# Attention and mixture of experts on eight cores: routing weights of the last three expert pairs through HBM instead of selection matmuls

## The edit

The weights of pairs 5, 6 and 7 no longer come through TensorE. VectorE writes the plain float32 weights into columns 32 to 47 of `comb_hl` as well, so the transposes put them into partitions 32 to 47 of the routing bank. ScalarE copies these 16 rows to SBUF (`comb_rows`) ahead of `comb_t`; SP stores them to HBM, waits until they are there, and reads each of six rows back repeated over 64 partitions, into one tile for each pair (`comb_b`). For these pairs `silu` is written back into its gate bank, VectorE multiplies it by `comb_b` first (`weighted_silu`) and by the up bank then (`closed`). The gate of pair 7 takes bank 5 in place of bank 6. `select_of` 5, 6 and 7 are gone.

```diff
+SELECTED = 5
+ROWS = 2 * E
...
-        ps_gate = [bank[1], bank[6]]
+        ps_gate = [bank[1], bank[6], bank[1], bank[6], bank[1], bank[6], bank[1], bank[5]]
...
+            sp.wait_ge(s["comb_rows_set"], 1)
+            sp.dma_start(rows_dram[:, :], comb_rows[ROWS:ROWS + E, :]).then_inc(s["rows_out"], 16)
+            sp.wait_ge(s["rows_out"], 16)
+            for c in range(SELECTED, PAIRS):
+                for e in range(2):
+                    sp.dma_start(comb_b[c][e * H:(e + 1) * H, :],
+                                 rows_dram[2 * c + e:2 * c + e + 1, :].broadcast_to([H, OWN])).then_inc(spread_in[c], 16)
...
-                nc.scalar.activation(silu[c][:], ps_gate[c % 2][:], ACT.Silu).then_inc(s["silu_set"], 1)
+                to = silu[c] if c < SELECTED else ps_gate[c]
+                nc.scalar.activation(to[:], ps_gate[c][:], ACT.Silu).then_inc(s["silu_set"], 1)
...
             act.wait_ge(s["comb_ps"], 1)
+            nc.scalar.copy(comb_rows[ROWS:ROWS + E, :], ps_route[ROWS:ROWS + E, :]).then_inc(s["comb_rows_set"], 1)
             nc.scalar.copy(comb_t[:], ps_route[:]).then_inc(s["comb_t_set"], 1)
...
+            def weighted_silu(c):
+                dve.wait_ge(s["silu_set"], c + 1)
+                dve.wait_ge(spread_in[c], 32)
+                nc.vector.tensor_tensor(prod[c][:], comb_b[c][:], ps_gate[c][:], ALU.mult).then_inc(s["prod_set"], 1)
+
+            def closed(c):
+                dve.wait_ge(s["prod_set"], c + 1)
+                dve.wait_ge(s["up_ready"], c + 1)
+                nc.vector.tensor_tensor(hfull[c][:], prod[c][:], ps_up[c % 2][:], ALU.mult).then_inc(s["hfull_set"], 1)
...
             nc.vector.tensor_tensor(comb_hl[:, :, 0:E], chosen[:], scale, ALU.mult)
+            nc.vector.tensor_tensor(word(comb_hl[:, :, ROWS:ROWS + E]), chosen[:], scale, ALU.mult)
             nc.vector.tensor_tensor(comb[:], chosen[:], scale, ALU.mult).then_inc(s["route_dve"], 1)
...
-                if c >= 2:
+                if c == LAST:
+                    pe.wait_ge(s["hfull_set"], 4)
+                elif c >= 2:
                     pe.wait_ge(s["silu_set"], c - 1)
...
             def up_of(c):
-                if c >= 2:
+                if c - 2 >= SELECTED:
+                    pe.wait_ge(s["hfull_set"], c - 1)
+                elif c >= 2:
                     pe.wait_ge(s["prod_set"], c - 1)
...
             up_of(6)
-            select_of(5)
             down_of(1)
             gate_of(7)
-            select_of(6)
             down_of(2)
             down_of(3)
-            select_of(7)
             up_of(7)
```

More of the change, by code:

```diff
@@ L135, in attention_moe_kernel @@
         comb_t = sb("comb_t", [P, OWN], f32r)
-        silu = [sb(f"silu{c}", [P, OWN]) for c in range(CHUNKS)]
+        comb_rows = sb("comb_rows", [P, OWN])
+        comb_b = {c: sb(f"comb_b{c}", [P, OWN]) for c in range(SELECTED, PAIRS)}
+        silu = [sb(f"silu{c}", [P, OWN]) if c < SELECTED or c == SHARED else None for c in range(CHUNKS)]
         prod = [sb(f"prod{c}", [P, OWN]) for c in range(PAIRS)]
@@ L170, in attention_moe_kernel @@
             gu_hi_set gu_lo_set dn_hi_set dn_lo_set select_zero comb_zero
-            logit_ps half_dve half_logit_set tanh_set route_dve comb_set comb_ps comb_t_set
+            logit_ps half_dve half_logit_set tanh_set route_dve comb_set comb_ps comb_t_set comb_rows_set rows_out
             gate_ready up_ready silu_set prod_set comb_ready hfull_set shared_ps silu_shared_set shared_set shared_hi_set h_hi_set
@@ L175, in attention_moe_kernel @@
         x_loaded = [ctx.enter_context(nc.semaphore(f"x_loaded{k}")) for k in range(PIECES)]
+        spread_in = {c: ctx.enter_context(nc.semaphore(f"spread_in{c}")) for c in range(SELECTED, PAIRS)}
+        rows_dram = nc.dram_tensor("rows_dram", (E, OWN), f32, kind="Internal").ap()
         block = ctx.enter_context(nc.Block())
@@ L600, in _ @@
             share(1)
-            for c in range(3, LAST):
+            for c in range(3, SELECTED):
                 product(c)
                 share(c - 1)
[L604 to L609, removed]
+            share(SELECTED - 1)
+            for c in range(SELECTED, LAST):
+                weighted_silu(c)
+                closed(c)
+            weighted_silu(LAST)
             dve.wait_ge(s["up_ready"], PAIRS)
@@ L766, in gate_of @@
                 pe.wait_ge(s["gu_lo_set"], c + 1 if c < 5 else c + 2)
-                if c >= 2:
+                if c == LAST:
+                    pe.wait_ge(s["hfull_set"], 4)
+                elif c >= 2:
                     pe.wait_ge(s["silu_set"], c - 1)
-                split_product(ps_gate[c % 2][:], c * CHUNK_W).then_inc(s["gate_ready"], 1)
+                split_product(ps_gate[c][:], c * CHUNK_W).then_inc(s["gate_ready"], 1)
             def up_of(c):
-                if c >= 2:
+                if c - 2 >= SELECTED:
+                    pe.wait_ge(s["hfull_set"], c - 1)
+                elif c >= 2:
                     pe.wait_ge(s["prod_set"], c - 1)
```

## What the kernel has to compute

```python
x = x + attn(layernorm(x))          # tanh(x W1) W2 scores, cumulative weighted mean
xf = layernorm(x).reshape(-1, 128)
scores = sigmoid(l2norm(xf) @ l2norm(gate_w).T)          # 16 experts
topk_scores, topk_idx = top_k(scores, 8)
combine = sum(one_hot(topk_idx, 16) * (topk_scores / sum(topk_scores))[..., None], axis=1)
g = einsum('nd,edh->neh', xf, w_gate)                    # d = 128, h = 64
u = einsum('nd,edh->neh', xf, w_up)
y = einsum('neh,ehd->ned', silu(g) * u, w_down)
x = x + einsum('ned,ne->nd', y, combine) + silu(xf @ sw_gate) * (xf @ sw_up) @ sw_down
```

## Where the time went without the edit

| | us |
|---|---|
| median of 3 runs | 48.21 |
| the three runs | 48.17, 48.21, 48.52 |
| the profiled execution | 47.79 |
| its span, slowest core (3) | 45.9 |
| spans of the eight cores | 45.3 to 45.9 |
| busy in the span: TensorE, VectorE, ScalarE, GpSimd | 41.0, 29.6, 23.2, 27.4 |

### Profiler output for the unedited kernel

How to read it: one execution, slowest core, us unless ns; L and a number is a source line. 1 busy time by engine, 2 the same in 40 slices (tenths; PEclk the granted TensorE clock), 3 DMA queues, 4 the chain that set the end, 5 groups by cost and what they waited for, 6 DMA issues and landing times.

```text
span 45.9 us, 737 instructions; the slowest of 8 cores (45.3 to 45.9 us)
## 1 busy us (share of the span) xinstructions
PE 41.0 (89%) x232; PEld 30.8 (67%) x232; DVE 29.6 (64%) x101; ACT 23.2 (51%) x46; POOL 27.4 (60%) x36
## 2 busy tenths in 40 slices
PE   0999997799998899997999999999999999999700
PEld 0333343479855767595999878868898889899500
DVE  2206675559247899988537999899960975297210
ACT  0066197745508999504208759459812939414300
POOL 4950967002910899560670059999999999992000
PEclk9999999999999999999999999999999999999999
DMA  0098699999300000000000000000000000000042
GB/s 0 21 348 126 110 214 228 272 329 366 99 11 0 0 0 0 7 0 0 14 0 0 0 0 0 0 0 0 0 0 0 0 0 0 14 0 0 0 148 80
DMA packets 1667, 2.74 MB, mean 60 GB/s; under 512 B 336, under 2 KB 1248, under 8 KB 1664
## 3 DMA queue, kind: packets, MB, share of 16 engines
q1 hardware_dynamic: 1056, 2.29, 18.2%
q10 hardware_dynamic: 608, 0.40, 2.8%
HBM read 2.44 MB, written 0.26 MB: 59 GB/s over the span
## 4 chain that ended last, share of the span: by engine, by line
PE 77%; DVE 11%; issue 2%; POOL 2%; ACT 1%
PE bank L630 13%; PE bank L736 9%; PE bank L740 9%; PE bank L737 9%; PE bank L646 5%; PE bank L809 5%; PE bank L783 4%; PE bank L805 4%; PE bank L806 4%; PE bank L652 4%; PE bank L682 3%; DVE att L490 2%; DVE bn L384 2%; POOL rstd L350 2%; PE bank L641 2%
## 5 line engine op out<-in xcount | busy, mean ns | idle before, releaser
L630 PE MATMUL bank<-warm 128*128 128x512 bf16 x32 | 10.7, 472 | 1.1 <-DVE warm L378 1.1
L372 POOL TENSOR_TENSOR h_lo<-hfull,h_hi 128x512 fp32r<-128x512 f32 x7 | 8.8, 1292 | 0.1
L338 POOL TENSOR_TENSOR gu_lo<-gu,gu_hi 128x256 fp32r<-128x256 f32 (+1 forms) x9 | 6.1, 703 | 2.3 <-DVE xw L456 2.3
L736 PE MATMUL bank<-xft_hi,gu_hi 128*128 128x512 f32 (+1 forms) x20 | 7.4, 373 | 0.0
L630 PEld LDWEIGHTS bank<-warm 128*128 128x128 bf16 x32 | 3.7, 121 | 5.3 <-issue 3.3
L737 PE MATMUL bank<-xft_hi,gu_lo 128*128 128x512 f32 (+1 forms) x20 | 7.1, 360 | 0.0
L740 PE MATMUL bank<-xft_lo,gu_hi 128*128 128x512 f32 (+1 forms) x20 | 7.0, 366 | 0.0
L276 ACT ACTIVATE silu<-bank 128x512 f32<-128x512 f32 x8 | 4.7, 594 | 3.1 <-PE bank L740 3.0
L553 DVE TENSOR_TENSOR hfull<-prod,bank 128x512 f32<-128x512 f32 x7 | 4.7, 683 | 2.2 <-PE bank L783 2.2
L280 ACT CAST h_hi<-hfull 128x512 fp32r<-128x512 f32 x7 | 4.2, 618 | 2.0 <-DVE hfull L553 1.9
L548 DVE TENSOR_TENSOR prod<-silu,bank 128x512 f32<-128x512 f32 x7 | 4.8, 684 | 0.1
(11 more groups left out here) (122 smaller groups left out, 79.1 us busy)
## 6 DMA issues: line engine op xcount, KB each, us to landing
gu<-gate_up SPq DMA_DIRECT2D x1, 576.0 KB, 9.1
dn<-down_w SPq DMA_DIRECT2D x1, 576.0 KB, 10.4
gu<-gate_up SPq DMA_DIRECT2D x1, 512.0 KB, 7.9
xin<-x ACTq DMA_DIRECT2D x2, 128.0 KB, 3.7
xin<-x SPq DMA_DIRECT2D x2, 128.0 KB, 3.3
select_f<-pair_select SPq DMA_DIRECT2D x1, 128.0 KB, 10.1
out_t<-result_t ACTq DMA_DIRECT2D x1, 128.0 KB, 1.8
out_t<-result_t SPq DMA_DIRECT2D x1, 128.0 KB, 1.7
```

The lines of the kernel that those rows point to most:

```text
L338: nc.gpsimd.tensor_tensor(gu_lo[:, cols], gu[:, cols], word(gu_hi[:, cols]), ALU.subtract).then_inc(s["gu_lo_set"], 1)
L372: nc.gpsimd.tensor_tensor(h_lo[c][:], hfull[c][:], word(h_hi[c][:]), ALU.subtract).then_inc(s["h_lo_pool"], 1)
L630: mm(bank[free][:], warm[:], warm[:].unsqueeze(1).broadcast_to([P, TILES, P]), start=True, stop=True)
L736: mm(out_[:, tokens], gu_hi[:, cols], xft_hi[:, tokens], start=True, stop=False)
```

## On the chip

New time over old: 0.9946, so faster.

The changed kernel took 48.02 us (median of 20 runs, 47.73 to 48.46), the kernel before 48.30 (20 runs, 48.02 to 48.52); the ratio is 0.9946 with a 95% interval of 0.9928 to 0.9964. So it is 0.26 us faster (0.17 to 0.35), within the 1% that was forecast, but not the 0.03 of the sum. The profiled execution took 47.84 us with a span of 46.1 (core 4); of before it was 47.79 and 45.9.

What follows compares the result with a forecast made beforehand. TensorE and GpSimd were taken as both full, TensorE 0.17 us behind; -0.17 and +0.14 gave -0.03, so 47.76 us profiled and 48.18 us on the median, which stands 0.42 higher; range 47.85 to 48.70.

Steps and rivals of the forecast that it cites:

- the sum: Whole kernel: -0.17 us that TensorE can use, +0.14 from GpSimd's later start, all else hidden: -0.03 us.
- Two engines are full, and TensorE is 0.17 us behind GpSimd: From 26.9 us to `down_low(6)`: TensorE needs 7.73 us, GpSimd 7.56; only 0.17 of 0.70 us can reach the end.
- VectorE has room in both stretches: The two stretches from 26.9 us on, 7.16 and 7.54 us long: VectorE was taken to have room there.
- The third copy delays GpSimd by 0.14 us: VectorE's added write ahead of `comb_set`, which GpSimd waits for: 0.14 us later, bounds 0.08 and 0.22.
- The 16-row copy costs ScalarE 0.47 us and TensorE 0.07: ScalarE's copy ahead of `comb_t`: TensorE's 0.07 us hidden by its wait at `down_of(0)`; `h_shared` ready at 29.63, wanted at 29.87.
- The loads are hidden: SP's store and six loads ahead of `weighted_silu` 5 to 7: cost zero; the rival of late loads had 0.08.
- `silu` in its bank costs nothing: ScalarE's `silu` written back to its bank: no change from 0.60 us; the rival of a slower `silu` 6 had 0.12.
- The port rival: VectorE's `h_lo` 7 meets GpSimd's `h_lo` 6, one blocks the other; TensorE slips 0.05 to 0.1 us: 48.25, chance 0.10.
- All else under cover: Whole kernel: every effect besides the -0.17 and +0.14 us was taken as hidden, adding nothing to the time.

Runs made afterwards that it cites:

- the additions alone: Kernel before plus the third weights copy, the 16-row copy, the store and six loads, with nothing removed: ratio to before 1.0033.
- the moved copy: Changed kernel with ScalarE's 16-row copy behind `comb_t` instead of ahead of it: ratio to before 0.9978.
- the DMAs alone: Kernel before plus seven DMAs on SP's queue (a 32 KB store, six repeated loads that nothing reads): ratio to before 1.0008.
- the second chain relieved: Changed kernel, 16-row copy behind `comb_t`, third weights copy on ScalarE, `h_hi` 3 ahead of `silu` 6, `h_lo` 1 on VectorE: 47.61 us against before's 48.19.

## Review

### Why the prediction was right or wrong

- *Two engines are full, and TensorE is 0.17 us behind GpSimd; of the three matmuls' 0.70 us only that reaches the end.* Right and shown: 0.18 by the additions alone against the change, no wait for `h_lo` 6 before and 0.45 us after (0.5 predicted), and 0.52 us when GpSimd has one less to make.
- *VectorE has room in both stretches* was misread: in the first it is busy 6.88 of 7.16 us, as full as GpSimd. It did no harm, as TensorE's one wait for VectorE there is 0.29 us before and 0.28 after.
- *The third copy delays GpSimd by 0.14 us.* Right: from the first write to `dn_lo` 0.76 us before and 0.90 after, means of eight cores.
- *The 16-row copy costs ScalarE 0.47 us and TensorE 0.07, and `h_shared` is ready when GpSimd comes to it.* **This step failed.** I took the step of the 128- and the 64-partition instructions. The copy of 16 partitions advanced ScalarE by 0.61 us (28.43 to 29.04), and it started 0.02 us after `silu` 3 ended, where `comb_t` before started 0.11 us ahead of that end (28.07, `silu` 2 and 3 lasting to 28.18). On the cores shown `comb_t` came 0.75 us later after the first write (1.92 to 2.67 us), not 0.47. TensorE lost 0.33 us at `select_of(0)` and not 0.07, which is more than the 0.17 that it had waited at `down_of(0)`. And `h_shared` was late for GpSimd, which started its `h_lo` 0.23 us later after the first write (6.56 to 6.79), not 0.14. GpSimd was the later of the two: TensorE still waited 0.07 at `down_of(0)`, and with its loss taken away (the moved copy) the tail was the same. So the tail came out 0.05 us longer where the sum said 0.03 less.
- *The loads are hidden.* Right: the loads landed 2.9 to 3.5 us after issue, no product waits for one, and the DMAs alone move nothing. Two steps of that reckoning were off without harm: the six loads were issued 0.62 us apart and not 0.47, and a product that needs the one before it started 0.71 after that one and not 0.79. The last load landed at 36.9, and `weighted_silu` 7 wanted it at 39.2.
- *`silu` in its bank costs nothing.* Right: 582 ns into the bank, 597 into SBUF (medians of three and five). The Trainium skill, "ScalarE: Activation LUTs", section "Step-by-step: what each stage is for", says that ScalarE writes PSUM faster than SBUF; these two medians agree with that, by 15 ns.
- *The port rival* had its mechanism and not its price. `h_lo` 7 on VectorE met GpSimd's last: its first half took 1.18 us, its second 0.41 (0.42 and 0.43 before). The first half ended 0.28 us after GpSimd's last (42.27 against 41.99), where the rival had 0.4; TensorE wanted it at 42.39, so nothing was lost. The rule of the Trainium skill, "SBUF — State Buffer", section "Who interferes with whom", is borne out: two SBUF inputs on VectorE against a GpSimd operation that reads SBUF, and the later one blocks.
- *All else under cover* was wrong for what no row shows. The time outside the span fell from 1.90 to 1.71 us, and this, less the 0.05 of the tail, is 0.14 of the measured 0.26 (the 1.90 is from the other sets of runs of before; the spans of the twenty in that comparison are not recorded). The rest (0.03 to 0.21 by the interval) is not attributed; the fronts vary by more than that.

So the forecast of no change within 1% held for the reason given: GpSimd lets only 0.18 us of the three matmuls reach the end, and its own later start takes as much or more back. That the time moved the way of the sum's -0.03 is luck: the part that the sum was about got 0.05 longer, and what can be traced of the 0.26 us, 0.14 of them, came from a place that the sum did not have.

### What to carry to other kernels

Before taking work off a full engine, look for the second chain that runs beside it and read how far ahead it is at the last point where they meet: that distance is the most that can be gained, and each delay that the edit puts on the second chain is taken from it, also one that comes by way of a third engine. With the second chain relieved too, the tail got 0.45 us shorter here, where without it it got 0.05 longer. Where a few tenths of a microsecond are the question, measure the stretch that was changed by itself on all cores, since the time of the whole can move for a reason that is nowhere in it.

### What the runs showed of the hardware

- One more ScalarE instruction, on a single element, shortened the time outside the span from 1.93 to 1.71 us; one more on VectorE did not (1.91).
- A ScalarE copy of 16 partitions (32 to 47) by 512 took a step of 0.60 to 0.61 us on either side, where instructions of 64 and 128 partitions that follow each other at once step by 0.47 to 0.53. Whether the number of partitions or their place does it was not separated.
- Loads that repeat one 2 KB row of HBM over 64 partitions landed after 2.9 to 3.5 us, six in succession issued 0.62 us apart, while the store of 16 such rows took 1.6.
- VectorE and GpSimd took turns on `h_lo`: 1.53 us for a VectorE subtraction of the size of a product that takes 0.69, and 1.74 us for GpSimd's next in place of 1.30.
